# A 16-row decoder layer whose five engines take their pieces from one flat table in a new order

### What does this kernel compute?

```python
# x: (16, 128, 256) float32; 16 rows of 128 tokens
x = x + attention(layernorm(x))                  # 16 heads of 16, rotary, causal softmax
x = x + gated_long_conv(layernorm(x), ctx)       # causal convolution by k (8 heads), skip, gate by ctx
x = x + moe(layernorm(x))                        # shared expert + top 4 of 16 experts, 176 wide
# moe:
topk_w, topk_idx = jax.lax.top_k(routing_probs, 4)
shared = _silu_mul(x @ shared_gate_up.T, 704) @ shared_down.T * sigmoid(x @ shared_gate_vec.T)
acc = acc + _silu_mul(x @ w_gu.T, 176) @ w_d.T * cw[:, None]     # for each expert
```

### Which lines change?

The step tables, the drain table and the three tables for the weight units are gone. Each engine has one flat list of turns, a piece and its row (or unit) each, over all 16 rows. The order of the pieces is new on every engine, though most keep their lag in rows. Weight splits (`unit`), weight loads (SyncE's `unit`), the bias and router-weight splits, constant copies, two waits of GpSimd (`const`, `skip`) and the filler matmuls (`idle7`, `idle0`) are turns as well. The logits piece has one more wait, since `re` may now lie further behind. The turns that are cut here go on in the same manner to row 15.

```diff
--- before.py
+++ after.py
@@ -48,33 +48,150 @@
 RING = 3
 
 
-ORDER = {n: [(p.split(":")[0], int(p.split(":")[1])) for p in pieces.split()] for n, pieces in {
-    "PE": "px:5 ga1:5 v:2 sc01:2 up0:5 sc23:2 up1:5 pt0:2 cv0:3 Th0:5 pt1:2 at0:2 cv1:3 cv2:3 t5:4 pt2:2 Th1:5 "
-          "at1:2 pt3:2 qk:1 at2:2 at3:2 ro:4 ga0:4 t2:2 cv3:3 t1:0 wo:2 dn:5 t4:3 Tq:1 t3:2 Tk:1 ",
-    "ACT": "kh2:4 ex2:3 nm3:5 hh0:6 ph1:3 ex3:3 xh:5 ph2:3 hh1:6 ph3:3 kh3:4 qb:2 nm1:1 gt:5 lg:5 hi2:3 re:6 "
-          "th0:5 tq:2 tk:2 nm2:3 cq:2 vT:3 ck:2 th1:5 hi1:1 kh0:3 vh:2 kh1:3 ex0:2 ex1:2 ph0:2 ",
-    "DVE": "tp:5 ag2:3 pk:5 ve2:3 tql:2 s10:5 nr2:3 tkl:2 mr:5 mk:5 cg:5 st1:0 lm:5 fin:6 r2:4 pf:5 st3:4 pn:5 ag3:4 "
...
-    "SP": "load_x:0 store_shared:6 load_ctx:2 ",
-}.items()}
-DEPTH = 8
-
-PREPARE = {(2,4): (2,), (2,14): (3,), (2,24): (4,), (3,6): (5,), (3,10): (6,), (3,16): (7,), (3,20): (8,),
...
-LOAD = {(1,2): (3,4), (2,2): (5,6,7,8), (3,2): (9,10,11,12), (4,2): (13,14,15,16), (5,2): (17,18), (6,2): (19,20),
...
+TURNS = {
+    "PE":
+        "t1:0 idle7:18 qk:0 idle7:8 idle7:12 Tq:0 Tk:0 v:0 t1:1 sc01:0 sc23:0 idle0:3 pt0:0 pt1:0 qk:1 at0:0 pt2:0 pt3:0 "
+        "at1:0 at2:0 at3:0 idle0:5 t2:0 idle0:4 wo:0 idle0:8 Tq:1 Tk:1 t3:0 t1:2 v:1 sc01:1 sc23:1 cv0:0 pt0:1 pt1:1 "
+        "at0:1 cv1:0 pt2:1 cv2:0 pt3:1 at1:1 at2:1 at3:1 qk:2 t2:1 cv3:0 wo:1 t4:0 Tq:2 t1:3 t3:1 Tk:2 v:2 sc01:2 sc23:2 "
+        "cv0:1 pt0:2 pt1:2 at0:2 cv1:1 at1:2 t5:0 cv2:1 pt2:2 pt3:2 qk:3 at2:2 at3:2 ga0:0 t2:2 ro:0 cv3:1 wo:2 t4:1 Tq:3 "
...
+    "ACT":
+        "nm1:0 bias:0 hi1:0 unit:0 unit:1 qb:0 unit:2 unit:3 nm1:1 tq:0 tk:0 cq:0 ck:0 hi1:1 vh:0 unit:4 ex0:0 ex1:0 "
+        "ph0:0 ex2:0 ph1:0 ex3:0 unit:5 ph2:0 ph3:0 qb:1 hi2:0 unit:6 unit:7 nm1:2 tq:1 tk:1 unit:8 nm2:0 cq:1 vT:0 "
+        "route:0 ck:1 kh0:0 vh:1 hi1:2 kh1:0 ex0:1 ex1:1 ph0:1 kh2:0 ex2:1 ex3:1 ph1:1 ph2:1 unit:9 ph3:1 kh3:0 unit:10 "
+        "unit:11 qb:2 nm1:3 hi2:1 unit:12 tq:2 tk:2 nm2:1 cq:2 vT:1 ck:2 kh0:1 hi1:3 vh:2 kh1:1 ex0:2 ex1:2 ph0:2 kh2:1 "
...
+    "DVE":
+        "st1:0 ag1:0 ve1:0 nr1:0 bias:0 lo1:0 unit:0 unit:1 copies:0 st1:1 ag1:1 ve1:1 nr1:1 rc:0 rsum:0 tql:0 tkl:0 "
+        "st1:2 unit:2 mx0:0 ag1:2 mx1:0 mx2:0 ve1:2 lo1:1 mx3:0 unit:3 unit:4 unit:5 rcp:0 on:0 rc:1 nr1:2 lo2:0 rsum:1 "
+        "r1:0 st2:0 ag2:0 ve2:0 tql:1 nr2:0 tkl:1 skip:0 unit:6 unit:7 mx0:1 mx1:1 mx2:1 unit:8 lo1:2 st1:3 ag1:3 mx3:1 "
...
+    "POOL":
+        "rt1:0 rt1:1 rs:0 rt1:2 rs:1 rt2:0 kv0:0 kv1:0 kl0:0 kl1:0 kv2:0 sk1:0 kl2:0 rt1:3 sk2:0 kv3:0 kl3:0 sko:0 rs:2 "
+        "rt2:1 kv0:1 kv1:1 kl0:1 kv2:1 rt3:0 kl1:1 kl2:1 kv3:1 sk1:1 rt1:4 sk2:1 kl3:1 rs:3 sko:1 rt2:2 kv0:2 kv1:2 rt3:1 "
...
+    "SP":
+        "unit:3 zero:0 unit:4 unit:5 unit:6 unit:7 unit:8 unit:9 unit:10 x:3 unit:11 unit:12 x:4 unit:13 unit:14 zero:1 "
+        "unit:15 c:2 unit:16 x:5 unit:17 unit:18 c:3 c:4 zero:2 x:6 unit:19 unit:20 c:5 x:7 unit:21 zero:3 zero:4 unit:22 "
+        "unit:23 acc:0 x:8 unit:24 zero:5 zero:6 c:6 c:7 acc:1 acc:2 zero:7 x:9 acc:3 unit:25 unit:26 c:8 unit:27 x:10 "
+        "zero:8 zero:9 acc:4 zero:10 unit:28 x:11 unit:29 c:9 unit:30 acc:5 unit:31 x:12 unit:32 zero:11 zero:12 zero:13 "
+        "c:10 unit:33 zero:14 unit:34 x:13 unit:35 c:11 zero:15 acc:6 c:12 x:14 x:15 c:13 acc:7 c:14 acc:8 acc:9 c:15 "
+        "acc:10 acc:11 acc:12 acc:13 acc:14 ",
...
-DRAIN_FROM = NB + 1
-DRAIN = {n: [(p.split(":")[0], int(p.split(":")[1])) for p in pieces.split()] for n, pieces in {
-    "PE": "px:12 ga1:12 v:15 sc01:15 up0:12 sc23:15 up1:12 pt0:15 cv0:14 Th0:12 pt1:15 at0:15 cv1:14 cv2:14 t5:13 "
...
-            pieces = {"load_x": load_x, "load_ctx": load_ctx, "store_shared": store_shared}
+            pieces = {"x": load_x, "c": load_ctx, "acc": store_shared, "zero": clear, "unit": load_unit}
             sp.wait_ge(s_filled, 3)
-            for s in range(NB + DEPTH):
-                if 0 <= s - 2 < NB:
-                    clear(s - 2)
-                for n, (name, behind) in enumerate(ORDER["SP"]):
-                    for u in LOAD.get((s, n), ()):
-                        load_unit(u)
-                    row = s - behind
-                    if 0 <= row < NB and not (name == "load_x" and row < 3) and not (name == "load_ctx" and row < 2) \
-                            and not (name == "store_shared" and row == NB - 1):
-                        pieces[name](row)
-
+            for name, n in turns("SP"):
+                pieces[name](n)
...
-            first_rows = {(0, "t1"): (18, 7), (1, "qk"): (8, 7), (1, "t1"): (12, 7), (2, "sc23"): (3, 0), (2, "at3"): (5, 0),
-                          (2, "t1"): (4, 0), (2, "wo"): (8, 0)}
             pe.wait_ge(s_filled, 3)
             keep_busy(8, 7)
             pe.wait_ge(s_ident, 16)
-            for s in range(DRAIN_FROM):
-                for name, behind in ORDER["PE"]:
-                    if 0 <= s - behind < NB:
-                        pieces[name](s - behind)
-                    if (s, name) in first_rows:
-                        keep_busy(*first_rows[(s, name)])
-            for name, row in DRAIN["PE"]:
+            for name, row in turns("PE"):
+                if name in ("idle7", "idle0"):
+                    keep_busy(row, int(name[-1]))
+                    continue
                 pieces[name](row)
                 if (name, row) in table_after:
                     table_after[name, row]()
...
                 routed.wait(act, row)
                 picked_done.wait(act, row - 2)
+                ex_done.wait(act, row - 2)
                 nc.scalar.activation(lgp[row % 2][:, 0:EXPERTS], bank("ro", row)[:, 0:EXPERTS], ACT.Copy, scale=1.0 / WS)\
...
-            for s in range(DRAIN_FROM):
-                if s == 2:
-                    split_unit(0)
-                    act.wait_ge(s_bias, 32)
-                    nc.scalar.activation(brow[:], stage[:, RING - 1, :], ACT.Copy, scale=WS).then_inc(s_const_hi, 1)
-                    split_unit(1)
-                if s == 3:
-                    act.wait_ge(s_late, NLATE)
-                    nc.scalar.activation(wr[0][:], wr_f[:], ACT.Copy, scale=WS).then_inc(s_const_hi, 1)
-                for n, (name, behind) in enumerate(ORDER["ACT"]):
-                    for u in PREPARE.get((s, n), ()):
-                        split_unit(u)
-                    if 0 <= s - behind < NB:
-                        pieces[name](s - behind)
-            for name, row in DRAIN["ACT"]:
+            def bias_hi(_):
+                act.wait_ge(s_bias, 32)
+                nc.scalar.activation(brow[:], stage[:, RING - 1, :], ACT.Copy, scale=WS).then_inc(s_const_hi, 1)
+
+            def route_hi(_):
+                act.wait_ge(s_late, NLATE)
+                nc.scalar.activation(wr[0][:], wr_f[:], ACT.Copy, scale=WS).then_inc(s_const_hi, 1)
+
+            pieces |= {"unit": split_unit, "bias": bias_hi, "route": route_hi}
+            for name, row in turns("ACT"):
                 pieces[name](row)
 
 
...
+            pieces |= {"unit": split_unit, "bias": bias_lo, "copies": copies, "skip": skip_scaled, "route": route_lo}
+            for name, row in turns("DVE"):
                 pieces[name](row)
...
-            for s in range(DRAIN_FROM):
-                if s == 1:
-                    pool.wait_ge(s_const, NCONST)
-                if s == 3:
-                    pool.wait_ge(s_once, 4)
-                for name, behind in ORDER["POOL"]:
-                    if 0 <= s - behind < NB:
-                        pieces[name](s - behind)
-            for name, row in DRAIN["POOL"]:
+            def const_loaded(_):
+                pool.wait_ge(s_const, NCONST)
+
+            def skip_ready(_):
+                pool.wait_ge(s_once, 4)
+
+            pieces |= {"const": const_loaded, "skip": skip_ready}
+            for name, row in turns("POOL"):
                 pieces[name](row)
 
...
+def turns(engine):
+    return [(t.split(":")[0], int(t.split(":")[1])) for t in TURNS[engine].split()]
```

More of the change, by code:

```diff
@@ L48 @@
 RING = 3
-ORDER = {n: [(p.split(":")[0], int(p.split(":")[1])) for p in pieces.split()] for n, pieces in {
[10 rows of a table removed]
-}.items()}
-DEPTH = 8
-PREPARE = {(2,4): (2,), (2,14): (3,), (2,24): (4,), (3,6): (5,), (3,10): (6,), (3,16): (7,), (3,20): (8,),
[4 rows of a table removed]
-PREPARE_LO = {(2,9): (2,), (2,15): (3,), (2,30): (4,), (2,40): (5,), (3,30): (6,7), (3,42): (8,),
[4 rows of a table removed]
-LOAD = {(1,2): (3,4), (2,2): (5,6,7,8), (3,2): (9,10,11,12), (4,2): (13,14,15,16), (5,2): (17,18), (6,2): (19,20),
-    (7,2): (21,22,23), (8,2): (24,25), (9,2): (26,27), (10,2): (28,29), (11,2): (30,31), (12,2): (32,33,34),
-    (13,2): (35,),}
+TURNS = {
[31 rows of a table added]
+    "ACT":
[31 rows of a table added]
+    "DVE":
[51 rows of a table added]
+    "POOL":
[26 rows of a table added]
+}
 PSUM_ORDER = (
@@ L1410, in _ @@
                 pieces |= {f"s1{c}": shared_gate(c), f"s2{c}": shared_up(c), f"hl{c}": inner_split(c)}
```

(45 more changed lines are left out.)

### What did one profiled run look like?

One profiled execution on the slowest core, in us unless ns is written; L12 is line 12 of the kernel. 1 busy time (PEld: TensorE's weight loads), 2 busy tenths in 40 slices (PEclk: granted clock), 3 DMA queues, 4 the chain that ended last, 5 costly groups with the idle time before them and its releaser, 6 DMA issues.

```text
span 607.9 us, 18533 instructions
## 1 busy us (share of the span) xinstructions
PE 575.1 (95%) x5887; PEld 466.1 (77%) x5887; DVE 479.1 (79%) x1454; ACT 413.0 (68%) x1060; POOL 387.7 (64%) x419
## 2 busy tenths in 40 slices
PE   8889899999999999999999999998899999999991
PEld 3558679888898898888888889876677777777770
DVE  4657788878878688798877776687688899999993
ACT  4876876878768778787686775832266666666661
POOL 1146768879888888878787877776300355555563
PEclk9998999999999999999999999989999999999996
DMA  7826333243243332423222020011444578877853
GB/s 227 295 80 174 92 111 122 80 132 116 92 135 79 114 115 62 148 83 129 90 87 86 14 87 24 32 45 63 146 128 135 175 222 237 235 238 233 243 179 112
DMA packets 55681, 78.99 MB, mean 130 GB/s; under 512 B 7202, under 2 KB 46370, under 8 KB 55588
## 3 DMA queue, kind: packets, MB, share of 16 engines
q1 hardware_dynamic: 37300, 48.56, 26.4%
q0 software_dynamic: 6912, 18.88, 10.2%
q10 hardware_dynamic: 11376, 10.36, 4.9%
HBM read 44.48 MB, written 33.29 MB: 128 GB/s over the span
## 4 chain that ended last, share of the span: by engine, by line
PE 78%; issue 7%; POOL 6%; DVE 4%; ACT 3%; DMA 1%; POOLq 0%; DVEq 0%; ACTq 0%
PE ps L832 12%; PE ps L705 9%; PE ps L597 7%; PE ps L632 6%; PE ps L528 5%; PE ps L727 5%; PE ps L855 4%; PE ps L652 3%; PE ps L585 3%; PE ps L636 3%; PE ps L844 3%; PE ps L821 3%; POOL kv_lo L1577 2%; PE ps L568 2%; PE ps L558 2%
## 5 line engine op out<-in xcount | busy, mean ns | idle before, releaser
L1577 POOL TENSOR_TENSOR kv_lo<-kv,kv_hi 128x512 f16<-128x512 f32 x64 | 80.9, 1265 | 30.2 <-ACT kv_hi L972 29.5
L1643 POOL DMA_INDIRECT toeplitz_lo<-y_slots,slots x44 | 42.5, 965 | 81.0 <-DMA y_slots<-kv 61.6
L832 PE MATMUL ps<-w_gate_up_hi,toeplitz_hi 128*128 x316 | 84.0, 314 | 1.4 <-DVE toeplitz_hi L1482 1.1
L1565 POOL TENSOR_TENSOR kv<-ctx_t_sb,v_t 128x512 f32<-128x512 f32 x60 | 64.9, 1090 | 16.0 <-ACT v_t L962 15.9
L1609 POOL DMA_INDIRECT x_slots<-x_norm,slots x60 | 65.0, 1084 | 15.1 <-issue 14.3
L942 ACT ACTIVATE probs<-ps,row_neg_max 128x128 f32<-128x128 f32 x256 | 71.5, 391 | 0.3 <-DVE row_neg_max L1150 0.3
L597 PEld LDWEIGHTS ps<-v_ones,probs_t 128*128 128x128 f32 x512 | 62.2, 192 | 2.2
L597 PE MATMUL ps<-v_ones,probs_t 128*128 128x17 f32 x512 | 60.7, 256 | 0.0
L1537 POOL TENSOR_TENSOR ln_rstd<-ln_var,minus_half 128x1 f32<-128x1 f32 x48 | 30.3, 632 | 43.1 <-DVE ln_var L1105 43.1
L632 PE MATMUL ps<-kv_hi,toeplitz_hi 128*128 128x128 f16 x256 | 56.7, 221 | 1.3 <-POOL kv_lo L1577 0.7
L632 PE MATMUL ps<-kv_hi,toeplitz_lo 128*128 128x128 f16 x256 | 56.6, 221 | 0.0
(11 more groups left out here) (238 smaller groups left out, 2058.0 us busy)
## 6 DMA issues: line engine op xcount, KB each, us to landing
stage<-in_w_units SPq DMA_DIRECT2D x36, 512.0 KB, 3.7
x_slots<-zeros SPq DMA_DIRECT2D x15, 512.0 KB
toeplitz_hi<-x_slots SPq DMA_DIRECT2D x40, 128.0 KB, 2.8
y_slots<-stage ACTq DMA_DIRECT2D x40, 128.0 KB
y_slots<-kv ACTq DMA_DIRECT2D x39, 128.0 KB
kv_hi<-x_slots SPq DMA_DIRECT2D x20, 128.0 KB
x_slots<-zeros SPq DMA_DIRECT2D x1, 2432.0 KB
kv_lo<-x_slots SPq DMA_DIRECT2D x19, 128.0 KB
```

Of the source, the lines that this page charges most:

```text
L832: last = nc.tensor.matmul(psum[2 + t % 2][:, 0:2 * INTER], bxT[a][t % 2][:, kc, :], egu[b][:, bass.ds(e, 1), kc, :].rearrange("p a n -> p ...
L1565: nc.gpsimd.tensor_tensor(kv[g % 2][:], cs.broadcast_to([P, SIDE, SIDE, SIDE]), vs.broadcast_to([P, SIDE, SIDE, SIDE]), ALU.mult).then_inc ...
L1577: nc.gpsimd.tensor_tensor(flat(kvh[1][g % 2]), kv[g % 2][:].rearrange("p h j i -> p (h j i)"), flat(kvh[0][g % 2]), ALU.subtract).then_inc ...
L1643: pool.indirect_dma_start(out=yg[n][j], out_offset=None, in_=ybuf[0:(last_tile(row, j) + 1) * P], in_offset=bass.IndirectOffsetOnAxis(ap=s ...
```

### How fast was the old version?

| | before |
|---|---|
| device time, median of 3 | 609.69 us (607.63 to 611.21) |
| profiled execution, span | 607.9 us |
| TensorE busy | 575.1 us (95%), 5887 matmuls |
| VectorE busy | 479.1 us (79%) |
| ScalarE busy | 413.0 us (68%) |
| GpSimd busy | 387.7 us (64%) |
| chain that ended last | TensorE 78%, issue 7%, GpSimd 6%, VectorE 4%, ScalarE 3%, DMA 1% |

### What was expected?

The prediction took TensorE's matmuls to bound the long middle, so gains could come only at the two ends: 4 us plus 2 us, less 1 us for new waits, 5 of 609.7 us, likeliest 604.5 us, range 597 to 612.5.

### Faster or slower?

New time over old: 1.0535, so slower.

The changed kernel took 643.18 us (median of 4 runs, 640.92 to 655.89; the ratios here leave out one run at a lower granted clock, 655.89, and in the last experiment below one more, 637.54), the kernel before 610.12 us on the same chip. The ratio is 1.0535, with a 95% interval of 1.0502 to 1.0567: 5.35% slower, about 33 us, where 5 us less were forecast. The profiled execution took 643.23 us, with a span of 641.3 us.

The account below looks back on a forecast made before the run.

Parts of the forecast that it names:

- the middle: From 90 to 390 us: TensorE busy 299.52 of 300 us, can't get shorter than its matmuls, so no gain.
- new short waits: Between 90 and 390 us: 1 us of loss, taken off the gains expected at the two ends.
- The way to the other side: VectorE's or ScalarE's new order releases one TensorE piece late: 0.4 us in 13 steps, 615 us; slower by over 0.5%: 0.20.
- TensorE's idle time in the first 90 us: Start of the kernel: 11.78 us idle, of which a third, 4 us, was to be gained.
- its idle time at the end of the first part: From 390 us to the first expert tile at 438 us: 5.83 us idle, a third, 2 us, to be gained.
- The expert part: After 438 us: 170 us with 14.81 idle, same instructions, only starting earlier.

Follow-up runs that it names:

- the last experiment below: Changed kernel with, in GpSimd's list, the scatters of rows 0 to 12 and two turns of row 15 (rt3:15, pg:15) moved back: 629.69 us, ratio 1.0299.

### Why was the prediction wrong?

The main cause of the 5.35% (643.18 against 610.12 us) is the new order of GpSimd. With its list alone put back the kernel took 623.52 us (ratio 1.0231, 1.0171 to 1.0291), which is 3.04 of the 5.35 points. Moving only two things in that list gave 629.69 us (1.0299, 1.0238 to 1.0359). The first are the indirect scatters, which write a row into the tiles of its experts; they went back to two on each side of the turn that takes the root of the second layer norm. The second are two turns of the last row, which went back behind scatters.

- The prediction said that the change can't make the middle shorter than its matmuls, gave the middle nothing, and took 1 us off for new short waits in it. The first half holds; the failed step is the second, the 1 us. The step of a row grew from 24.6 to 27.1 us over twelve steps, 29.5 us in all, from the first down projection of the shared expert to the 13th. The prediction took it from TensorE's 299.52 busy us of 300, beside GpSimd's 245, that TensorE alone set the time there. But GpSimd runs in order. It had 24.5 us a step with some 20 us of work (245.29 of 300, of 24.5), and the rest was made of short waits: for the variance from VectorE, and for the normalised row (`v_t`) and the high part of a product (`kv_hi`) from ScalarE. The old order had put scatters, whose data were there, exactly into two of these waits. In four of the new steps all four stood behind the root; in one of these GpSimd idled for 2.6 us and then ran 4 scatters of 1.27 us while the first product was due. In others all four stood in front of it. Its waits for the variance rose from 12.1 to 39.2 us in all. Of this a part reached TensorE: with two scatters on each side again the last down projection came 8.1 us earlier, and with GpSimd's whole list put back 10.6 us.
- The way to the other side was named as a wait of 0.4 us a step, through the new order of VectorE or ScalarE, 615 us. The form was right (pieces released late), the size and the main engine were not: 2.5 us a step, and most of the loss goes with GpSimd's list. TensorE's own waits in the middle are still put down mostly to ScalarE and VectorE, and only 1.9 us of them to GpSimd (`kv_lo`), yet putting back GpSimd's list alone took away over half of the loss. These 2.5 us hold the share of the other lists too: with the lists of GpSimd and SyncE put back the kernel still took 619.92 us (1.0183), so some 11 us come from the orders of TensorE, ScalarE and VectorE. How these three share it stays open.
- Of TensorE's idle time in the first 90 us a third, 4 us, was to be gained. The start gave 1.0 us: the first down projection started at 104.2 us instead of 105.2. TensorE was busy for 79.28 of the first 90 us, not 78.22.
- Of its idle time at the end of the first part a third, 2 us, was to be gained. The last three rows went 4.0 us faster, but the first expert tile then waited 6.89 us for its data. Two turns of row 15 on GpSimd, a layer-norm root that idled 4.89 us and a bookkeeping turn that idled 3.72 us, had been put in front of 12 and 11 scatters, of which at most the four of row 15 needed them. With these two put back, together with the other scatters, the gap from the last down projection to the first tile fell from 9.90 to 2.85 us, its value before.
- The expert part was only to start earlier. It has the same length within 2 us (171.6 against 169.7) but starts 31.5 us later.
- SyncE's new order, with weight loads, row loads and clears in one queue, looked like a rival since ScalarE stood 3.60 us for one weight unit. With SyncE's list put back alone that wait was gone, and the kernel took 641.2 us (1.0528), no measurable difference.

The Trainium skill, page "Perfetto Trace Analysis", section "Identifying the Most-Contended Engine", says that the busy share of the matmuls is no good measure of how near TensorE is to its limit. The traces of the two kernels agree: of the 33.4 us by which the span grew, only 19.3 show as TensorE not busy (52.1 against 32.8 us), and 14.1 as more busy time (589.2 against 575.1 us) for the same 5887 matmuls.

### What carries over to other kernels?

An engine that runs its list in order and is busy for 80% of a step can still hold up the others: count its work together with the waits inside its step, and look at what the order puts into each wait. Work whose inputs are long there, such as a scatter, can fill the wait in front of a turn that needs another engine; here two on each side of such a turn did better than the mixed places of the new list. At the end of a phase ask the same of every turn that waits for another engine: here two of them, of 0.22 and 0.55 us of work, held back a dozen scatters and cost 7 us.

### What did the runs show of the hardware?

TensorE's granted clock fell in the kernel after in a stretch where the profile calls TensorE fully busy. The busy time by stretch, from 122 us on:

```profile
core 0: us, PE busy (x) PEld busy (x) DVE busy (x) ACT busy (x) POOL busy (x), PEclk, DMA share, GB/s
122.00:124.00 2.00, 2.00 (x14) 1.29 (x12) 1.23 (x3) 1.72 (x4) 1.42 (x2) 1.00 0.20 27
124.00:126.00 2.00, 2.00 (x20) 2.00 (x19) 1.09 (x4) 1.41 (x4) 0.43 (x1) 1.00 0.66 236
126.00:128.00 2.00, 2.00 (x22) 1.62 (x23) 1.59 (x5) 0.38 (x1) 1.61 (x2) 0.86 0.16 59
128.00:130.00 2.00, 2.00 (x27) 2.00 (x25) 0.46 (x2) 1.95 (x5) 1.97 (x3) 0.50 0.22 76
```

The clock went from 1.00 (2.4 GHz) to 0.50 (1.2 GHz). The 14 to 27 matmuls in each row are not few: the kernel before had 3552 in 300 us, some 24 in 2 us, at a clock of 1.00. So these rows don't show why the clock fell. It fell again from 294.7 us on, for 6.8 us, and there TensorE had been idle:

```profile
292.00:294.00 2.00, 0.82 (x8) 0.49 (x5) 0.00 (x0) 0.00 (x0) 1.98 (x4) 1.00 1.06 390
294.00:296.00 2.00, 0.15 (x1) 0.15 (x2) 1.97 (x6) 1.73 (x3) 0.50 (x1) 0.68 0.83 296
296.00:298.00 2.00, 2.00 (x10) 2.00 (x11) 1.37 (x8) 0.43 (x2) 0.57 (x1) 0.50 0.35 115
```

TensorE waited 3.04 us for a result of VectorE (`conv_gated`) and went on at 295.85 us. This late release cost twice, by the wait and by matmuls at half the clock after it. The mean clock of the span was 0.967 against 0.987. Worked out from clock and span (1 - 0.967 of 641.3 us, 1 - 0.987 of 607.9 us), 21.2 against 7.9 us of full clock are missing. By this estimate the lower clock itself took at most the 13.3 us between them, as some of it fell where nothing ran. The Trainium skill, page "TensorE: Matmul & The Clock Gate", Part 1, has the clock gated to 1.2 GHz by default and released by activity; both levels stand in the rows above.
